# A selective-scan block whose DRAM transfers are cut per lane, with the silu work reordered

## The diff under test

Each transfer to or from `diag_dram` that spanned both lanes (128 partitions, three-level address) becomes two, one for each lane of 64 partitions. The zero fills move into SyncE's list, at position 4, behind the store of C and the eight loads of `c_rep` of the first batch. In ScalarE's list the table of silu moves off the integer positions at which exponentials stand; silu of z goes ahead of that of u, and in the first batch it has a place of its own, far earlier, with its own two table loads. The gate's position follows, and the x projection is placed half a pair later.

```diff
-            put_shared(pair(13), "xp", 0, b, 7.4, pace=2)
+            put_shared(pair(13.5), "xp", 0, b, 7.4, pace=2)
...
         def silu_at(b):
-            return b * U + (29 if b == 0 else 24 if b + 1 < BATCHES else 8)
+            return b * U + (15 if b == 0 else 24 if b + 1 < BATCHES else 8)
 
         def silu(b):
-            pos = silu_at(b)
+            pos = silu_at(b) + 0.02
             put(pos, "act", "silu_table")
+            put(pos + 0.1, "act", "silu_z", 0, b)
+            if b == 0:
+                put(pos + 0.2, "act", "exp_table")
+                pos = 28.8
+                put(pos, "act", "silu_table")
             if b + 1 < BATCHES:
-                put(pos + 0.1, "act", "silu_u", 0, b + 1)
-            put(pos + 0.2, "act", "silu_z", 0, b)
-            put(pos + 0.3, "act", "exp_table")
+                put(pos + 0.3, "act", "silu_u", 0, b + 1)
+            put(pos + 0.4, "act", "exp_table")
...
-                done = max((q + 1) * PASS + SUM_LAG + 1.4, silu_at(b) + 1.6)
+                done = max((q + 1) * PASS + SUM_LAG + 1.4, silu_at(b) + 3)
                 put(done, "dve", "gate", b, c)
                 put_shared(done + 1.1, "yt", c, b, 1.2)
+        put(4, "sp", "zero")
...
-        def stored_diag(s):
-            return bass.AP(diag_dram.tensor, s * T, [[LANE_AT, LANES], [ROW, LR], [1, T]])
+        def stored_diag(s, r):
+            return bass.AP(diag_dram.tensor, r * LANE_AT + s * T, [[ROW, LR], [1, T]])
...
-            sp.wait_ge(diag_zero, 1)
-            for s in range(SETS):
-                sp.dma_start(stored_diag(s), diag[:, SETS].rearrange("p k t n -> p (k t n)")).then_inc(diag_zeroed, 16)
...
+                elif what[0] == "zero":
+                    sp.wait_ge(diag_zero, 1)
+                    for s in range(SETS):
+                        for r in range(LANES):
+                            zeros = diag[r * LR:(r + 1) * LR, SETS].rearrange("p k t n -> p (k t n)")
+                            sp.dma_start(stored_diag(s, r), zeros).then_inc(diag_zeroed, 16)
                 elif what[0] == "diag":
...
-                    sp.dma_start(diag[:, no % RS].rearrange("p k t n -> p (k t n)"), stored_diag(s)).then_inc(diag_loaded[no % RS], 16)
+                    for r in range(LANES):
+                        rows = diag[r * LR:(r + 1) * LR, no % RS].rearrange("p k t n -> p (k t n)")
+                        sp.dma_start(rows, stored_diag(s, r)).then_inc(diag_loaded[no % RS], 16)
```

More of the change, by code:

```diff
@@ L443, in _ @@
                     sp.wait_ge(taken["bct"], b + 1)
-                    sp.wait_ge(diag_zeroed, 16 * SETS)
+                    sp.wait_ge(diag_zeroed, 16 * LANES * SETS)
                     for i in range(RS):
                         if loads_of(i, b):
-                            sp.wait_ge(diag_loaded[i], 16 * loads_of(i, b))
+                            sp.wait_ge(diag_loaded[i], 16 * LANES * loads_of(i, b))
                     sp.dma_start(diagonals, bc_rows[:].rearrange("p s k n -> p (s k) n")).then_inc(diag_scattered, 16)
+                elif what[0] == "zero":
[4 more added lines that the diff above has]
+                            sp.dma_start(stored_diag(s, r), zeros).then_inc(diag_zeroed, 16)
                 elif what[0] == "diag":
@@ L631, in _ @@
                     elif c == 0:
-                        pe.wait_ge(diag_loaded[(b * SETS + j) % RS], 16 * loads_of((b * SETS + j) % RS, b) + 16)
+                        pe.wait_ge(diag_loaded[(b * SETS + j) % RS], 16 * LANES * (loads_of((b * SETS + j) % RS, b) + 1))
                     if j == 0:
```

## The program it belongs to

```python
xn = layernorm(x) * (1 + scale) + shift          # scale, shift, gate from silu(c) @ ada_w
x_in, z = split(xn @ in_proj_w.T)                # 512 channels each
u = silu(causal_conv4(x_in))
dt_r, B, C = split(u @ x_proj_w.T)               # 64, 16 and 16 columns
dt = softplus(dt_r @ dt_proj_w.T + dt_proj_b)
A = -exp(A_log)
for t in range(512):
    h = h * exp(dt[t] * A) + (dt[t] * u[t]) * B[t]   # 512 channels x 16 states
    y[t] = sum_over_states(h * C[t])
y = (y + u * D_param) * silu(z)
out = x + gate * (y @ out_proj_w.T)
```

## The kernel as it stood

| | |
|---|---|
| device time, median of 3 (range) | 522.26 us (521.23 to 524.1) |
| the profiled execution: its time, its span | 526.29 us, 524.4 us |
| busy: PE, DVE, POOL, ACT | 448.6, 372.2, 323.0, 294.9 us |
| PE's share of the span | 86% |
| idle of POOL before `prod` that `c_rep` ended | 78.3 us |
| idle of PE before `dbu` that loads of `diag` ended | 26.5 us |
| DMA engines busy, rate, from 37 to 48 us | 0.13, 52 GB/s |
| the same from 172 to 195 us | 0.44, 146 GB/s |
| fastest of the page's 40 slices | 280 GB/s |

### One profiled run, no edit

One profiled execution on the slowest core, in us unless ns is written; L12 is line 12 of the kernel. 1 busy time (PEld: TensorE's weight loads), 2 busy tenths in 40 slices (PEclk: granted clock), 3 DMA queues, 4 the chain that ended last, 5 costly groups with the idle time before them and its releaser, 6 DMA issues.

```text
span 524.4 us, 8923 instructions
## 1 busy us (share of the span) xinstructions
PE 448.6 (86%) x3624; PEld 327.5 (62%) x3624; DVE 372.2 (71%) x399; ACT 294.9 (56%) x410; POOL 323.0 (62%) x155
## 2 busy tenths in 40 slices
PE   8886089859998959989998967989999756999986
PEld 5343076647776737657676845657677655877773
DVE  2665079966879967688579765967757833889891
ACT  3475054594684743876855533695866681556520
POOL 1010099756977827667787735657787634889880
PEclk9999579979999998989999887989999965999999
DMA  7411370000224250001033250001023324000101
GB/s 269 147 52 52 115 280 1 1 0 3 15 86 144 89 185 13 21 1 6 20 114 116 86 184 26 2 20 6 1 83 118 118 93 134 1 21 1 61 0 41
DMA packets 28152, 35.79 MB, mean 68 GB/s; under 512 B 14224, under 2 KB 16912, under 8 KB 28112
## 3 DMA queue, kind: packets, MB, share of 16 engines
q1 hardware_dynamic: 28112, 35.23, 20.6%
HBM read 30.80 MB, written 4.42 MB: 67 GB/s over the span
## 4 chain that ended last, share of the span: by engine, by line
PE 35%; SPq 15%; DMA 10%; DVE 9%; POOL 6%; ACT 6%; issue 4%; POOLq 0%; DVEq 0%; ACTq 0%
SPq L468 13%; PE dbu_ps L644 12%; DMA diag<-diag_dram 10%; PE y_ps L657 10%; POOL prod L504 6%; DVE h L876 5%; PE work_ps L601 3%; PE work_ps L572 3%; DVE u L839 2%; PE work_ps L582 2%; SPq L457 2%; PE work_ps L567 1%; PE dbu_ps L601 1%; ACT u L697 1%; ACT sz L701 1%
## 5 line engine op out<-in xcount | busy, mean ns | idle before, releaser
L504 POOL TENSOR_TENSOR prod<-h,c_rep 128x1024 f32<-128x1024 f32 x127 | 297.8, 2361 | 151.5 <-DMA c_rep<-c_dram 78.3
L876 DVE TENSOR_TENSOR_SCAN h<-d_a,dbu_ps 128x512 f32<-128x512 f32 x256 | 294.2, 1202 | 81.9 <-PE dbu_ps L644 59.8
L782 ACT ACTIVATE d_a<-dt,a_neg 128x512 f32<-128x512 f32 x256 | 179.4, 719 | 140.8 <-DVE h L876 140.3
L644 PE MATMUL dbu_ps<-diag,dtu_rows 64*128 64x128 f32 x2048 | 161.5, 299 | 37.6 <-DMA diag<-diag_dram 26.5
L644 PEld LDWEIGHTS dbu_ps<-diag,dtu_rows 64*128 64x128 f32 x2048 | 136.4, 201 | 89.6 <-issue 34.6
L657 PE MATMUL y_ps<-ident,prod 128*128 128x128 f32 x1024 | 145.9, 289 | 19.1 <-POOL prod L504 19.1
L657 PEld LDWEIGHTS y_ps<-ident,prod 128*128 128x128 f32 x1024 | 117.6, 146 | 46.0 <-POOL prod L504 21.7
L892 DVE TENSOR_TENSOR sz<-y_ps,sz 128x512 f32<-128x512 f32 x16 | 11.1, 691 | 29.2 <-PE y_ps L657 16.2
L567 PE MATMUL work_ps<-w_z,xn 128*128 128x512 f32 x60 | 30.3, 605 | 0.0
L839 DVE SCALAR_TENSOR_TENSOR u<-work_ps,vec,u 128x511 f32<-128x511 f32 (+2 forms) x36 | 26.5, 736 | 3.1 <-ACT u L732 2.7
L563 PE MATMUL work_ps<-xn,w_x 128*128 128x512 f32 x48 | 27.2, 650 | 0.0
(11 more groups left out here) (91 smaller groups left out, 273.9 us busy)
## 6 DMA issues: line engine op xcount, KB each, us to landing
c_rep<-c_dram SPq DMA_DIRECT2D x32, 512.0 KB, 16.4
diag<-diag_dram SPq DMA_DIRECT2D x24, 256.0 KB
x_sb<-in_x_rows SPq DMA_DIRECT2D x4, 512.0 KB, 4.3
xt_sb<-in_x_cols SPq DMA_DIRECT2D x4, 512.0 KB, 3.3
diag_dram<-diag SPq DMA_DIRECT2D x8, 256.0 KB
out_cols<-xt_sb SPq DMA_DIRECT2D x8, 256.0 KB, 2.1
diag<-in_ada_w SPq DMA_DIRECT2D x3, 512.0 KB, 6.2
w_x<-in_in_x_w SPq DMA_DIRECT2D x1, 512.0 KB, 6.7
```

Of the source, the lines that this page charges most:

```text
L504: nc.gpsimd.tensor_tensor(prod[:, g % RP].rearrange("p n t -> p (n t)"), h[:, g % RH].rearrange("p n t -> p (n t)"), c_rep[:, j, :], ALU.m ...
L644: op = nc.tensor.matmul(bank[:, k * P:(k + 1) * P], lhsT=rows[lane, k, :], rhs=diag[lane, (b * SETS + j) % RS, k].rearrange("p t n -> p (t ...
L782: nc.scalar.activation(d_a[:, i % RA, :], dt[:, q % RT, :], ACT.Exp, scale=a_neg[:, a_col:a_col + 1]).then_inc(da_ready, 1)
L876: nc.vector.tensor_tensor_scan(h[:, g % RH, n, :], d_a[:, i % RA, :], dbu, 0.0, ALU.mult, ALU.add).then_inc(scan_done, 1)
```

## Measured

New time over old: 0.8758, so faster.

The changed kernel takes 458.04 us (456.68 to 458.94, 4 runs) beside 523.1 us for the kernel before (521.23 to 524.1, 4 runs): a ratio of 0.8758, 95% interval 0.8721 to 0.8794. The profiled executions took 526.29 and 458.94 us, with spans of 524.4 and 457.2 us.

The account below looks back on a forecast made before the run. Between its stalls the kernel was taken as bound by TensorE, with four stretches waiting for DMA. First stall 19 + batch changes 20 + clock 4 + silu 5 = 48 us; 522 - 48 = 474 us, range 463 to 488.

Parts of the forecast that it names:

- the cause named for the DMA half: Zero fills and diagonal reads: a two-entry outermost address level leaves all the work to two of sixteen DMA engines.
- the silu order: ScalarE: two extra table loads of 1.28 us saved in each of the first three batches, partly hidden by TensorE: 5 us.
- the changes of batch: Three batch changes: two-engine diagonal reads hold up loads of C, PE idles 23 us; cut per lane, 20 us saved.
- the slow clock: The clock that falls with the stalls (0.59 in the last, 0.66 in the first) stays up: 4 us saved.
- The first stall: Near the start: zero fills delay the store of C to 45.43 us; fills behind the loads of C save 18 to 20 us.
- The strongest other side: 64-partition transfers use no more engines, issues crowd C's queue; batch changes cost 10 us more each: 530 us; slower: 0.02.

## Afterwards

### Why the prediction was wrong

The forecast was 474 us (463 to 488), a gain of 48 us; the gain was 65 us. The direction was right, and so was the cause named for the DMA half. The time fell 5 us below the range because two terms of the sum were too small: above all the silu order, put at 5 us and worth 16 to 18, with the wrong mechanism; and what the changes of batch cost, chiefly its term for the slow clock, put at 4 us. The DMA half alone gave 49 us where the forecast had 19 + 20 + 4 = 43.

**The main cause of the measured time** is the form of the DMA address. The fills and reads of the diagonals had an outermost level of two entries (the two lanes) and ran on two of the sixteen DMA engines. In the kernel before, the DMA engines were busy to a share of 0.13 at 52 GB/s while the fills ran; counting the packet records of the trace, exactly two were in flight for 22 of the 31.5 us. Cut per lane, the fills ran at a share of 0.97 and 337 GB/s when they were issued early (14 to 21 us), and together with the loads of C at 1.03 and 380 GB/s in the changed kernel (37 to 48 us). The Trainium skill, "DMA: Bandwidth & Descriptors", section "Why a DMA increments its semaphore by 16 and not by 1", says the number of engines is the largest up to 16 that divides both sides' slowest dimension; by that rule 2 before and 16 after, and the trace agrees. With the DMA part of the change alone the kernel took 476.2 us, where the kernel before, timed beside it, took 525.6 us: 49 us less. With only the two-entry address put back into the changed kernel it took 492.8 us, 33 to 35 us more than the changed kernel (by the ratios, by the times). With one transfer of all 128 rows again, but at one stride, it took 457.6 us, so cutting in two isn't what helps.

**The first stall: right in size, half right in cause.** The forecast took 18 to 20 us for it, since the fills held up the store of C. The first chunk fell from 48.3 to 27.7 us: 18.2 us less idle time of PE, and 2.4 us less busy time. But the forecast gave the gain to the fills' new place behind the loads of C, and it read their rate as 66 GB/s, 2 MB over the 31.52 us of their issue; they moved at 52 GB/s and were under way until about 60 us. So the late issue of the store at 45.43 us was half of the delay; the loads of C then waited until 61.14 us, as the store landed only behind the fills. With the fills back in their early place and cut per lane, the kernel took 457.3 us: they are through before C is ready. With the two-entry address and the late place, the first chunk kept its 27.7 us too. Either is enough.

**The changes of batch: mechanism right, the term too small.** The forecast added the idle time of PE in three windows of some 20 us each, 23 us, and took 20 of it; it put the clock that fell with all four stalls at 4 us. Over whole chunks PE idled for 26.9 us, of which 24.8 went; and TensorE was busy there for 78.8 us before and 69.3 after, for no fewer matmuls, 9.5 us less (11.9 us with the first stall), where the forecast had 4 us for the clock. So 34.3 us went there where the forecast had 20 and a part of 4; some 2 us of it came through the silu work in the last of the chunks, and up to 2.6 us of a single chunk is the clock's variation between executions. The windows had been laid around the stalls that caught the eye, and a PE busy at a lowered clock was read as work.

**The silu order: the step that failed.** The forecast counted two table loads saved in each of the first three batches, 2.6 us each, let TensorE hide a part, and gave 5 us. It measured 18 us (16 by the ratios to the kernel before): 476.2 us with the old order, 458.0 with the new. The loads were saved in batches 2, 3 and 4; in the first, an exponential still stands inside the block of silu of u. The cost wasn't ScalarE's own time (it is busy for 56% of the span before). VectorE's list is in order; the gate in it waits for silu of z, which came last in a block of some 10 us, and the scans stand behind the gate. In the kernel with the DMA part alone, those waits are 5.21, 4.89 and 4.88 us, 15.0 in all, against 0.8 in the changed kernel. TensorE then pauses, and its next matmuls are slow, as in 2.08 us for 16 that take 1.16 at full clock; 3.8 us of the gain lie in the last batch, where the gate has no such wait in either kernel, and their cause wasn't separated. The trace before showed the wait: VectorE's gate waited 13.0 us for silu of z, in three waits. With an exponential put back between the table load and the silu, and nothing else, the kernel took 472.9 us, 15 us more; 5.0 us of that, in the profiled run, are in the first batch, where the first tap of the convolution was caught behind the block and VectorE waited 3.81 us for it instead of 1.10. With silu of u ahead of silu of z in batches 2 and 3 it took 464.1 us, 6 us more. What the gate's later place and the early silu of z in the first batch are worth by themselves was not tried.

**The strongest other side,** that 64 partitions use no more engines and twice the issues crowd the queue, didn't occur: transfers of 64 partitions ran at a DMA share of 0.97 to 1.03, the fills' sixteen issues took 12.25 us where eight had taken 31.52, and no wait for `c_rep` is left.

### What to carry to other kernels

Look at the outermost level of a transfer's address on both sides: here two entries left all but two of the sixteen DMA engines idle, and it showed as a DMA share of 0.13, two sixteenths, at a constant 52 GB/s. A reordering on a lightly loaded engine is priced not by that engine's time but by what waits behind its result in another engine's in-order list: look for a wait on it on the engine that carries the critical operation. And a stall is measured over a stretch of fixed work, idle and busy time both: in the three chunks at the changes of batch, 24.8 us less waiting came with 9.5 us less busy time, as matmuls behind a pause ran slower (2.08 us for 16 that take 1.16 at full clock).

### What the runs showed of the hardware that was not expected

Packets of transfers on two engines hold up all others in the same queue far beyond their bytes. At the last change of batch in the kernel before, the DMA engines moved 142 GB/s at a share of 0.44, in turns of some 50 GB/s and up to 390 GB/s. Over the whole kernel a 512 KB load of C took 16.4 us to land (median); in the changed kernel it takes 5.2 us. A 16 KB store of C that was issued behind the fills took 8.6 us, the median one 1.6 us: 112 of the 128 packets of that store and its twin went at 53 us, and the last 16 at 60 us, when the fills were through.

Reading and filling at once reached 380 GB/s from 37 to 48 us of the changed kernel, well above the 280 GB/s that the forecast had taken from a slice of the page as the best rate; a slice of the page is a mean over 13 us.

A table load lasts 1.28 us in every trace here. In the changed kernel, one began at 186.42 us, 0.01 us after the operation before it had ended (185.70 + 0.71 = 186.41), and the next operation began 0.02 us after it (186.42 + 1.28 = 187.70, silu at 187.72). The Trainium skill, "ScalarE: Activation LUTs", section "What ACT_TABLE_LOAD costs", gives about 1283 ns for the load, which the trace bears out, and about 2.66 us for a switch with a drain; no such pause shows here on either side of the load, and the measurement decides.
